# An attention and experts kernel: y of two units set in place together, another order of tiles in the last part, the row of maxima's transfers issued by ScalarE

## The diff under test

The transfers of the row of maxima (`turn`) move from SP to ScalarE's queue, behind the reciprocal in ScalarE's step. `y_now` holds two units, and eight transfers of 64 KB set both in place once the second is normalised. The tiles of a sequence stay in the order 0, 3, 1, 2 in `yT`, so the mask's and the experts' inputs are transposed in that order, and x is loaded again, and the result stored, two tiles at a time.

```diff
-        scratch = sb("scratch", [P, 512])
+        scratch = sb("scratch", [P, 256])
-        y_now = sb("y_now", [P, 512])
+        y_now = sb("y_now", [P, 2, 512])
...
-        res = [vs1[:, 0:512], scratch[:]]
+        res = [vs1[:, 0:512], vs1[:, 512:1024]]
...
+        ORDER = (0, 3, 1, 2)
+        HALVES = (slice(0, 4, 3), slice(1, 3))
...  # SP
-            def turn(u):
...
-            def set_in_place(u):
-                p, b = 2 * (u // ROUND) + u % 2, u % ROUND // 2
-                sp.wait_ge(v_n, u + 1)
+            def set_in_place(m):
+                r, b = m // B, m % B
+                sp.wait_ge(v_n, 2 * m + 2)
                 for h in range(2):
                     for a in range(2):
-                        y = yT[h * DH + 32 * a:h * DH + 32 * a + 32, p, b * T:(b + 1) * T].rearrange("p (t c) -> p t c", c=P)
-                        for c, tiles in enumerate((y[:, 0:4:3, :], y[:, 1:3, :])):
-                            sp.dma_start(tiles, y_now[stream(h, c), a * 256:(a + 1) * 256].rearrange("p (t c) -> p t c", c=P)
-                                         ).then_inc(d_y[u % 2], 16)
+                        for c in range(2):
+                            t0 = b * T + c * 256
+                            sp.dma_start(yT[h * DH + 32 * a:h * DH + 32 * a + 32, 2 * r:2 * r + 2, t0:t0 + 256],
+                                         y_now[stream(h, c), :, a * 256:(a + 1) * 256]).then_inc(d_y[m % 2], 16)
             for u in range(UNITS):
-                turn(u)
...
-                if u > 1:
-                    set_in_place(u - 2)
-            set_in_place(UNITS - 2)
+                if u > 2 and u % 2:
+                    set_in_place(u // 2 - 1)
...
             for b in range(B):
-                sp.dma_start(x_again[b].rearrange("p (t c) -> p t c", c=C), x_v[:, b * TT:(b + 1) * TT, :]).then_inc(d_xa[b], 16)
-            set_in_place(UNITS - 1)
+                for c, tiles in enumerate(HALVES):
+                    sp.dma_start(x_again[b].rearrange("p (t c) -> p t c", c=C)[:, 2 * c:2 * c + 2, :],
+                                 x_v[:, b * TT:(b + 1) * TT, :][:, tiles, :]).then_inc(d_xa[b], 16)
+            set_in_place(UNITS // 2 - 1)
...  # ScalarE
+            def turn(u):
+                if u > 0:
+                    act.wait_ge(s_st, 6 * u)
+                act.wait_ge(v_t, u + 1)
+                for g in range(4):
+                    act.dma_start(mrow[0:DH + 1:DH, :].bitcast(F32).rearrange("h (j g p) -> h j g p", g=4, p=32)[:, :, g, :],
+                                  mxT[32 * g:32 * g + 2, :, :]).then_inc(d_m[u % 2], 16)
             def step(u, k, prev=True, more=True, far=True):
...
                 elif prev:
                     reciprocal(u - 1)
+                if more:
+                    turn(u + 1)
                 if far:
                     high_queries_of(u + 2, i)
...  # VectorE, normalise(u)
-                if u > 0:
-                    dve.wait_ge(d_y[(u - 1) % 2], 128 * ((u + 1) // 2))
+                m = u // 2
+                if m > 0:
+                    dve.wait_ge(d_y[(m - 1) % 2], 128 * ((m + 1) // 2))
...  # TensorE, last part
-                    last = nc.tensor.transpose(tb[b][:, j * P:(j + 1) * P], xhat[:, b * TT + j, :], ident[:])
+                    last = nc.tensor.transpose(tb[b][:, j * P:(j + 1) * P], xhat[:, b * TT + ORDER[j], :], ident[:])
```

More of the change, by code:

```diff
@@ L304, in _ @@
             for b in range(B):
-                sp.dma_start(x_again[b].rearrange("p (t c) -> p t c", c=C), x_v[:, b * TT:(b + 1) * TT, :]).then_inc(d_xa[b], 16)
-            set_in_place(UNITS - 1)
+                for c, tiles in enumerate(HALVES):
+                    sp.dma_start(x_again[b].rearrange("p (t c) -> p t c", c=C)[:, 2 * c:2 * c + 2, :],
+                                 x_v[:, b * TT:(b + 1) * TT, :][:, tiles, :]).then_inc(d_xa[b], 16)
+            set_in_place(UNITS // 2 - 1)
             for n, (b, t0, t1, _) in enumerate(PARTS):
                 sp.wait_ge(v_o, n + 1)
-                sp.dma_start(out_v[:, b * TT + t0:b * TT + t1, :],
-                             res[b % 2][:, t0 * C:t1 * C].rearrange("p (t c) -> p t c", c=C)).then_inc(d_out[b % 2], 16)
+                for c in range(t0 // 2, t1 // 2):
+                    sp.dma_start(out_v[:, b * TT:(b + 1) * TT, :][:, HALVES[c], :],
+                                 res[b % 2][:, 2 * c * C:2 * (c + 1) * C].rearrange("p (t c) -> p t c", c=C)).then_inc(d_out[b % 2], 16)
             for i in range(2):
-                sp.wait_ge(d_out[i], 16 * sum(b % 2 == i for b, _, _, _ in PARTS))
+                sp.wait_ge(d_out[i], 16 * B)
         @block.gpsimd
@@ L513, in _ @@
             high_keys_of(1, 1)
+            turn(0)
             for k in range(HEAD):
@@ L539, in split_high @@
                 else:
-                    u = ROUND * (r // 2) + 2 * b + r % 2
-                    act.wait_ge(d_y[u % 2], 128 * (u // 2 + 1))
+                    m = B * (r // 2) + b
+                    act.wait_ge(d_y[m % 2], 128 * (m // 2 + 1))
                 nc.scalar.activation(RING[n % len(RING)][0], source(n), ACT.Copy).then_inc(a_hi, 1)
@@ L698, in normalise @@
                 dve.wait_ge(s_y, u + 1)
-                if u > 0:
-                    dve.wait_ge(d_y[(u - 1) % 2], 128 * ((u + 1) // 2))
-                nc.vector.scalar_tensor_tensor(out=y_now[:].rearrange("p (a q) -> p a q", a=2),
+                m = u // 2
+                if m > 0:
+                    dve.wait_ge(d_y[(m - 1) % 2], 128 * ((m + 1) // 2))
+                nc.vector.scalar_tensor_tensor(out=y_now[:, u % 2, :].rearrange("p (a q) -> p a q", a=2),
                                                in0=bl[:].rearrange("p (a q) -> p a q", a=2), scalar=-1.0,
@@ L789, in _ @@
                             if b >= 2:
-                                dve.wait_ge(d_out[b % 2], 16)
-                            dve.wait_ge(d_xa[b], 16)
+                                dve.wait_ge(d_out[b % 2], 32)
+                            dve.wait_ge(d_xa[b], 32)
                             c = slice(t0 * C, t1 * C)
@@ L1020, in _ @@
                 for j in range(TT):
-                    last = mm(tb[b][0:AGAIN + E, j * P:(j + 1) * P], pick2[:, b * TT + j, :], ident_r[:],
+                    last = mm(tb[b][0:AGAIN + E, j * P:(j + 1) * P], pick2[:, b * TT + ORDER[j], :], ident_r[:],
                               start=True, stop=True)
```

## What the kernel has to compute

```python
xn  = layernorm(x)
kv  = (xn @ w_kv_down) @ w_kv_up;  k, v = split(kv)          # 16 heads of 64
q   = xn @ w_q
att = softmax(where(causal, q @ k.T * 64**-0.5, -inf))       # for each head
a   = (att @ v).reshape(4, 512, 1024) @ w_out
xhat = layernorm(xn);  pick = argmax(xn @ Wg.T)              # one expert a token
f   = sum over e of (pick == e) * (gelu((xhat*s_e + b_e) @ W1_e + b1_e) @ W2_e + b2_e)
out = x + a + f
```

## Baseline

| what | value |
|---|---|
| time, median of 3 runs (lowest to highest) | 366.78 us (364.02 to 367.08) |
| profiled execution: its time, its span | 364.89 us, 362.8 us |
| TensorE busy | 339.2 us, 93% of the span |
| VectorE busy | 292.6 us, 81% |
| ScalarE busy | 210.0 us, 58% |
| VectorE idle ahead of the normalisation (L701, 32 times) | 19.2 us, 17.8 of it until `yT<-y_now` transfers were done |
| TensorE idle ahead of the matmuls that read `mrow` | 0.7 us |
| transfers `yT<-y_now` | 256, 32 KB each, 1.9 us from issue to landing |
| transfers `mrow<-mxT` | 128, 1 KB each |

### Profiler output for the unedited kernel

The page is one execution under the profiler, slowest core; times in us unless marked ns, Lnnn a source line. Parts: engine busy times, 40 slices in busy tenths (PEclk is TensorE's granted clock), DMA queues, the critical chain, the costliest instruction groups (busy, mean ns, idle before and its releaser), DMA issues.

```text
span 362.8 us, 10830 instructions
## 1 busy us (share of the span) xinstructions
PE 339.2 (93%) x4104; PEld 275.0 (76%) x4104; DVE 292.6 (81%) x828; ACT 210.0 (58%) x435; POOL 218.0 (60%) x371
## 2 busy tenths in 40 slices
PE   1898898999999999999999999999999999999995
PEld 1494787788778888888788888887788888766784
DVE  5947887788778888888788888877888889498995
ACT  1721665566556666655555556665556565786871
POOL 5010688777666667667666767766667667731441
PEclk9975999999999999999999999999999999999999
DMA  7200001112211111122111111223111111141001
GB/s 252 77 0 2 0 11 38 32 35 86 60 32 39 35 28 39 29 85 60 33 36 34 31 31 32 89 62 90 31 32 31 31 37 34 37 135 28 29 29 58
DMA packets 28998, 17.16 MB, mean 47 GB/s; under 512 B 6890, under 2 KB 27540, under 8 KB 28948
## 3 DMA queue, kind: packets, MB, share of 16 engines
q1 hardware_dynamic: 28804, 16.42, 16.1%
q10 hardware_dynamic: 144, 0.07, 0.1%
HBM read 4.54 MB, written 1.05 MB: 15 GB/s over the span
## 4 chain that ended last, share of the span: by engine, by line
PE 84%; DVE 4%; ACT 3%; issue 3%; DMA 2%; POOL 2%; SPq 1%; DVEq 0%; POOLq 0%
PE st L870 22%; PE st L898 19%; PE by L840 8%; PE st L855 6%; PE bq L846 6%; PE by L881 4%; PE st L1063 2%; PE st L1058 2%; PE st L1057 2%; PE be L904 2%; PE be L905 2%; PE be L881 2%; DMA yT<-in_L_attn_x_dram 1%; DVE yT L607 1%; PE st L827 1%
## 5 line engine op out<-in xcount | busy, mean ns | idle before, releaser
L483 ACT ACTIVATE PR<-st 128x512 f32<-128x512 f32 (+1 forms) x192 | 87.2, 529 | 46.7 <-PE st L870 46.7
L365 POOL TENSOR_SCALAR_AFFINE_SELECT PR<-PR 128x256 f32<-128x256 f32 x128 | 49.1, 407 | 82.0 <-ACT PR L483 82.0
L898 PE MATMUL st<-PR,VS 128*32 128x128 f32 (+1 forms) x1792 | 75.9, 320 | 0.0
L898 PEld LDWEIGHTS st<-PR,VS 128*32 128x32 f32 x1792 | 56.6, 110 | 17.2 <-ACT PR L483 5.8
L369 POOL TENSOR_TENSOR PS<-PR 128x384 f32<-128x384 f32 x64 | 64.7, 1011 | 5.3
L466 ACT ACTIVATE QH<-by 128x512 fp32r<-128x512 f32 x32 | 19.2, 600 | 68.1 <-PE by L840 68.0
L375 POOL TENSOR_TENSOR PS<-PS,PR 128x256 f32<-128x256 f32 x64 | 49.0, 765 | 5.0
L870 PE MATMUL st<-QH,KH 64*128 64x512 f32 (+3 forms) x256 | 46.4, 337 | 0.1
L870 PE MATMUL st<-mrow,minus 64*128 64x512 f32 (+3 forms) x256 | 44.2, 323 | 0.7 <-DMA mrow<-mxT 0.6
L870 PE MATMUL st<-QL,KH 64*128 64x512 f32 (+3 forms) x256 | 44.2, 321 | 0.0
L870 PE MATMUL st<-QH,KL 64*128 64x512 f32 (+3 forms) x256 | 43.9, 320 | 0.0
(11 more groups left out here) (247 smaller groups left out, 814.0 us busy)
## 6 DMA issues: line engine op xcount, KB each, us to landing
yT<-y_now SPq DMA_DIRECT2D x256, 32.0 KB, 1.9
mrow<-mxT SPq DMA_DIRECT2D x128, 1.0 KB
w_qk<-w_later SPq DMA_DIRECT2D x3, 512.0 KB, 3.3
yT<-in_L_attn_x_dram SPq DMA_DIRECT2D x4, 256.0 KB, 3.8
yT<-in_L_attn_w_kv_up_dram SPq DMA_DIRECT2D x4, 256.0 KB, 5.8
w_v<-w_later SPq DMA_DIRECT2D x3, 256.0 KB, 2.6
yT<-in_L_attn_w_q_dram SPq DMA_DIRECT2D x1, 512.0 KB, 6.1
w_later<-in_L_attn_w_out_dram SPq DMA_DIRECT2D x1, 512.0 KB
```

What stands on the lines that cost most here:

```text
L365: nc.gpsimd.affine_select(out=blocks, in_=blocks, compare_op=ALU.is_ge, fill=0.0, base=0, pattern=[[0, 2], [1, P]], channel_multiplier=-1) ...
L483: nc.scalar.activation(PR[i][h][:, c0:c0 + w], st[h][bank_n][:, 0:w], ACT.Exp).then_inc(a_e, 1)
L898: last = mm(dst, VS[s][:, j, v0:v0 + 32], moved, start=j == 0, stop=j == 3 - c)
```

## Forecast, written ahead of the run

TensorE was taken to bound the attention steps, pausing for late y transfers that SP issues in order; 366.8 us less 5.7 us of pauses plus 1.5 us left at weight moves gave 362.6 us, range 359.5 to 369.

## Measured

Run time went up by 0.83%.

The changed kernel took 369.52 us (median of 4 runs, 368.36 to 370.98), the kernel before beside it 366.06 us (4 runs): a ratio of 1.0083, 95% interval 1.0044 to 1.0121. So it is slower by a little under 1%.

What follows compares the result with a forecast made beforehand.

Steps and rivals of the forecast that it cites:

- They just fit: ScalarE's sequencer, attention steps: four issues of the row of maxima end at 208.79 us, before the next queries copy at 208.86 us.
- 1.5 us of TensorE's pauses left at the three moves of the next weights: SP at three weight moves: still held until the values are projected, so about 1.5 us of pauses stays.
- Most of the 5.7 us of pauses comes back: TensorE ahead of first maxima matmuls, 60 to 320 us: halved y issues and SP without the row recover most of 5.7 us.
- The rival: ScalarE: issues wait for the reciprocal's end, some 30 steps each 0.2 to 0.3 us later, about 370 us; over 1% slower 0.16.
- The order of tiles and the transfers of the last part cost nothing: End of the kernel: order of tiles and transfers there add nothing on the path.

## Looking back

### Why the prediction was wrong

The prediction was 362.6 us, in a range of 359.5 to 369 us; the measured time is 369.52 us. **The main cause of the loss is that in the first two steps ScalarE's four issues of the row of maxima, 2.21 us each time, stand on its queue in front of work that is already due, in the changed kernel the copies of queries.** With the first three rows issued by SP and all else of the change kept, the kernel took 364.97 us, 0.9983 of before instead of 1.0083. With the issues left on ScalarE, but behind the copies of queries and keys in these two steps, it took 369.38 us: then the copy of values and the reciprocal waited for them, and TensorE for the row. In what follows, the copy of a unit is ScalarE's copy of the high part of its queries, of which each step has one.

- *"They just fit": the step that failed.* It held that four issues on ScalarE's sequencer cost nothing, since they begin behind the reciprocal and end before TensorE has made the next queries. This was read from one step near 200 us and taken for all. It is true of the steady steps: near 210 us the issues ran from 210.42 to 212.63 us and the copy began at 212.71 us, having waited 2.07 us for TensorE as before; in 25 of the 27 steps behind the copy of unit 4 that wait was 2.07 or 2.08 us. In the first step there is no reciprocal of an earlier unit, and in the second it stands behind the copies. There the copy began at 42.68 instead of 40.17 us, and at 52.87 instead of 47.42 us. From the copy of unit 1 to that of unit 4 the changed kernel took 34.26 us, the kernel before 28.29: 6.0 us. The Trainium skill, "Perfetto Trace Analysis", section "Sequencer Loop", describes each engine's sequencer as a loop that reads the next instruction and either pushes it into the engine's queue or, if it is a control instruction, executes it itself. The trace agrees in that what stood behind the issues waited: the 2.21 us of ScalarE's idle time ahead of the second of these copies are the four issues.
- *What the forecast did not have, the clock.* TensorE was busy 2.02 us of the 4 us from 40 to 44 us, where before it was busy 3.59. Then its granted clock fell from 1.00 to a mean of 0.66 of full speed, so partly to the lower of its levels, 1.2 GHz instead of 2.4. A group of 24 score matmuls took 2.96 us there, in a step at full clock 1.67. Twice 2.21 us of issues and these 1.3 us add up to 5.7 of the 6.0 us, but that is an estimate, and no run separates the issues from the clock. From copy to copy the loss was 3.6, 2.9 and -0.6 us, and 1.6 of the 3.6 lie ahead of the projection that the first late copy reads: the row of the first unit, which ScalarE issues too, was read 0.75 us later, and the clock from 36 to 40 us was 0.69 instead of 0.88. The granted clock of the kernel before, then of the changed kernel (stretch, its length, busy time with instructions of PE, PEld, DVE, ACT and POOL, then PEclk, DMA share and GB/s), and the group in the chain of waits of the changed kernel, then of the kernel before:

```profile
40.00:44.00 4.00, 3.59 (x28) 2.80 (x28) 3.20 (x6) 2.13 (x4) 3.76 (x6) 1.00 0.01 1
44.00:48.00 4.00, 3.95 (x38) 3.22 (x34) 3.04 (x15) 3.57 (x8) 3.59 (x9) 1.00 0.01 4
```

```profile
40.00:44.00 4.00, 2.02 (x12) 1.60 (x10) 1.00 (x3) 1.32 (x3) 3.68 (x7) 1.00 0.01 1
44.00:48.00 4.00, 3.90 (x32) 3.77 (x32) 4.00 (x14) 1.34 (x3) 3.09 (x6) 0.66 0.00 0
```

```profile
46.04 2.96 PE st L879 x24
```

```profile
88.67 1.67 PE st L870 x24
```

- *1.5 us of TensorE's pauses left at the three moves of the next weights: too small.* Measured were three pauses of about 1.3 us, 4.0 us. SP waits there until the values are projected, moves their weights, and only then issues eight y transfers, 5.16 us long; the next normalisation waits 2.09 us. With the y transfers put ahead of that move alone the pauses went and the kernel took 365.85 us, 1.0007 of before.
- *Most of the 5.7 us of pauses comes back: right away from the moves, but for another reason.* Between the copies of units 4 and 31 the kernel before took 239.30 us, the changed one 238.14, and with the y transfers put ahead of the move of the values' weights 234.96 us. The reason given was that SP is freed of the row of maxima. With that row alone moved to ScalarE, y still waited 15.2 us of the 17.8, and the stretch took 239.06 us. With y of two units and the row left on SP the wait was 5.8 us and the kernel took 364.51 us, 0.9965 of before. So the second half of `y_now`, with half the issues, took the waits away, and the row's move off SP did not. That y of two units is enough for the 234.96 us is not shown: with all rows on SP the stretch took 238.96 us, with the pauses at the moves in it and a granted clock of 0.69 behind one of them, and no run put the y transfers ahead of the move with all rows on SP. The Trainium skill, "DMA: Bandwidth & Descriptors", section "Issuing engines are not separate DMA queues", holds that issuing from several engines saves only the sequencer's time to initiate the transfers, which is usually small relative to the transfers themselves. Here it was not small: four transfers of 1 KB took 2.2 us to issue, and the last of the first four landed 1.5 us behind its issue. But the time saved was SP's, whose relief shortened the stretch by 0.2 us (239.06 instead of 239.30), and the time spent was ScalarE's, which set the pace in two steps.
- *The rival: did not occur.* It held that the issues begin only after the reciprocal on ScalarE has ended, and so delay each of some 30 steps by 0.2 to 0.3 us. Near 210 us the issues began at 210.42 us, while the reciprocal ran from 210.22 to 210.64 us, and from there to the copy of the next unit it was 8.67 us, as before. Its time of about 370 us was met by another mechanism.
- *The order of tiles and the transfers of the last part cost nothing: right.* From the copy of unit 31 to the end it was 65.5 us before and 65.4 after.

With both losses taken away the kernel took 362.41 us, 0.9890 of before (0.9851 to 0.9928). That is about the time forecast for the change, but not by its working, and so in part by luck: the row's move off SP brought next to nothing, the steps from unit 4 to 31 became 4.5 us shorter, and the first ones still took 1.8 us longer than before. Two places where the steps are not like the one that was read gave the gain away.

### What to carry to other kernels

A transfer's issue took its engine's queue for half a microsecond here, so before moving issues to a computing engine, look at every form of the step, the first and the last ones too, for what stands behind them in that queue, and not at the steady step alone. Where a buffer is waited for until its transfers have left, a second half of the buffer can be worth more than a freer queue; and on a queue that serves several purposes, put what is ready ahead of what must wait for another engine.

### What the runs showed of the hardware

An issue on ScalarE's queue cost about the same as on SP's: 531 ns at the median (516 at least) against 506 ns (503) for the same transfer of the row of maxima. The first of them on ScalarE's queue took longer, 1.15 us. An issue runs beside arithmetic already under way on ScalarE (issues from 210.42 us, an instruction from 210.22 to 210.64 us), but what is behind it in the queue does not start (a copy began at 52.87 us, behind four issues from 50.61 to 52.82 us). A y transfer of 64 KB took 597 ns to issue and 2.0 us to land, one of 32 KB 608 ns and 1.9 us: twice the bytes cost next to nothing more. A pause of TensorE of 2.1 us near 42 us was followed by a granted clock of 0.66, while later pauses of 1.3 us were not followed by a lower one (1.00 in every stretch from 60 to 320 us). With all rows of maxima on SP, a pause of 1.8 us near 104 us was followed by 0.69.
